# Layer two's first unit begun inside layer one's tail, with expert sets, gathers and D's share of x moved

### What does this kernel compute?

```python
x = L0_attn_x
xn = _layernorm(x, axis=-1)
s = _L0_attn_ref(xn, ...)          # linear attention, 16 heads of 64, gated
g = _silu(_L0_ffn_ref(xn, ...))    # 8 experts, top 2, and a shared one
x = x + s * g
xn = _layernorm(x, axis=-1)
s = _L1_attn_ref(xn, ...)          # below, once forward and once on the flipped sequence
g = _silu(_L1_ffn_ref(xn, ...))    # 4 experts, top 1, residual and layer norm
x = x + s * g

def _mamba2(x, in_w, conv_w, conv_b, dt_bias, A_log, Dp, norm_w, out_w):
    zxbcdt = x @ in_w.T
    ...
    dt = jax.nn.softplus(zxbcdt[..., D_INNER + CONV_DIM:] + dt_bias)
    xBC = jax.nn.silu(_dconv(xBC, conv_w, conv_b))      # causal, 4 taps
    ...
    y = _ssd(dt, A, xh, Bm, Cm) + Dp[None, None, :, None] * xh
    y = y.reshape(Bsz, L, D_INNER) * jax.nn.silu(z)
    y = y * jax.lax.rsqrt(jnp.mean(y * y, -1, keepdims=True) + EPS) * norm_w
    return y @ out_w.T
```

### Which lines change?

Unit 0's convolution, B and C, and gate input are made between the early places and the last group's turn; layer one's last turns and copies (last_group) follow them, on each engine. Unit 0's scan and weights come ahead of the late places and the tile table on VectorE, and its scaled x ahead of the late scatters on GpSimd. The names of the first unit get PSUM banks that layer one's last jobs don't use. The expert sets are in steps 1, 3, 5, 7 and 9. GpSimd issues 6, 4, 4 and 2 gathers in units 12 to 15, and each result is made in the first step in which its sum and its rows are there. For units 12 to 15 D's share of x is made by ScalarE in eight activations of 128x64, in place of one multiply of 128x512 on GpSimd.

```diff
-    return names
+    last = names.pop()
+    while len(names) % NB != names.index(("early",)) % NB:
+        names.append(HELD)
+    return names + [last]
 
 
...
 ROWS = B * T
+SKIP_ACT = 12
 GATHER_AT = 12
-GATHERS = 2
+GATHERS = (3, 2, 2, 1)
 OUT_TILES = sorted(range(NT), key=lambda t: max(UNITS.index((0, t)), UNITS.index((1, NT - 1 - t))))
 HALF_U = NU // 2
 ROOTS = [(range(2), range(NT // 2))] + [(range(d, d + 1), range(c, c + 1)) for d, c in UNITS[HALF_U:]]
...
 def eh_at(u):
-    return [(u - 0) // 2] if u % 2 == 0 and 0 <= (u - 0) // 2 < NQ1 else []
+    return [u // 2] if u % 2 and 0 <= u // 2 < NQ1 else []
 
 
...
 def gathers_at(u):
-    return OUT_TILES[GATHERS * (u - GATHER_AT):GATHERS * (u - GATHER_AT + 1)] if u >= GATHER_AT else []
+    z = u - GATHER_AT
+    return OUT_TILES[sum(GATHERS[:z]):sum(GATHERS[:z + 1])] if z >= 0 else []
+
+
+def results_at(u):
+    step = lambda n, t: max(HALF_U + 2 + n, next(s for s in range(NU) if t in gathers_at(s)) + 1)
+    return [t for n, t in enumerate(OUT_TILES) if step(n, t) == u]
 
 
...
 
-    names = conv_names(0) + [("z", 0), ("sums",), ("pos1",), ("L", 0, 0), ("L", 0, 1)] + unit_names(0) + conv_names(1)
+
+    first = attention_jobs()
+    used = {first.index(name) % NB for name in [("attn", G - 1), ("early",), ("x2f", G - 1), ("x2r", G - 1), ("dt", G - 1)]}
+    names = []
+    for name in conv_names(0) + [("z", 0)]:
+        while len(names) % NB in used:
+            names.append(HELD)
+        names.append(name)
+    names += [("tr", 0), ("bt", 0), ("sums",), ("pos1",), ("L", 0, 0), ("L", 0, 1), ("G", 0, 0), ("G", 0, 1)] + conv_names(1)
     for u in range(NU):
         names += [("y", u, 0), ("y", u, 1)]
         if UNITS[u][1] < NT - 1:
...
+                def last_group():
+                    x2_jobs(G - 1)
+                    dt_job(G - 1)
+
+                return last_group
 
 
...
                 full0(dve, "early")
                 place_tokens(dve, then, 0, NEARLY, psum0("early"), keep_early, by_expert(64), cum_early[:, :, :], by_token(128),
                              region[:, :], lambda m: taken0(m, "early"), lambda: done0(dve, "early")).then_inc(pos1_ready, 1)
-                dt_copies(G - 1)
+                return lambda: dt_copies(G - 1)
+
+
+            def early_left(eng):
+
+                full0(eng, "attn", G - 1)
 
 
...
                     pe.wait_ge(mamba_loaded, 96)
                     conv_jobs(0)
                     z_job(0)
+                    last_group()
+                    first_left(pe)
+                    turn_x(0)
+                    bc_products(0)
                     pe.wait_ge(a_ready, 1)
                     o = open1(pe, "sums")
                     pe.matmul(o[:, 0:NDT], causal[:, :], flat_dt(r_dt), start=True, stop=True)
...
                     filled1(pe.matmul(o[:, 64:64 + E1 * GT], ones[:, :], picks, start=True, stop=True), "pos1")
                     pe.wait_ge(decays_ready, 1)
                     L_jobs(0)
-                    turn_x(0)
-                    bc_products(0)
                     conv_jobs(1)
                     pe.wait_ge(experts_loaded, 64)
                     pe.wait_ge(outw_ready, 1)
...
 
                 @block.scalar
                 def _(act):
-                    first_scalar(act)
-                    first_left(act)
-
-                    act.wait_ge(alog_ready, 1)
-                    act.activation(expA[:, :, :], alog[:, :, :], ACT.Exp).then_inc(expA_ready, 1)
...
-                    act.wait_ge(mamba_loaded, 96)
+                    last_group = first_scalar(act)
 
                     def bc(u):
                         d, k = UNITS[u][0], u % 2
...
+
+                    def skip_x(u):
+                        d, k = UNITS[u][0], u % 2
+                        act.wait_ge(xD_ready, u)
+                        act.wait_ge(sum_ready, u - 1)
+                        done1(act, "tr", u)
+                        for b in range(B):
+                            for h in range(MH):
+                                r = slice(h * HD, (h + 1) * HD)
+                                m = act.activation(xD[:, k, b, r], xtok[:, k, b, r], ACT.Copy, scale=dskip2[:, d, b, h:h + 1])
+                        m.then_inc(xD_ready, 1)
 
                     def put_y(u):
...
                             tokens(u + 1)
+                            if u + 1 >= SKIP_ACT:
+                                skip_x(u + 1)
                         for q in fin_at(u):
                             last_silu(q)
...
+                    early_left(act)
+                    act.wait_ge(mamba_loaded, 96)
                     bc(0)
                     z_silu(0)
+                    last_group()
                     x_silu(0)
+                    first_left(act)
+                    act.wait_ge(alog_ready, 1)
+                    act.activation(expA[:, :, :], alog[:, :, :], ACT.Exp).then_inc(expA_ready, 1)
...
                     tokens(0)
...
 
+                    early_left(pool)
                     for h in range(MH):
                         m = pool.tensor_copy(ident4[:, h, :], ident[:, :])
                     m.then_inc(ident4_ready, 1)
+                    early_scatters()
+                    first_left(pool)
                     pool.memset(zero4[:, :], 0.0)
                     pool.memset(eps_b[:, :], 1e-5).then_inc(eps_ready, 1)
+                    pool.wait_ge(decays_ready, 1)
+                    scale_x(0)
                     pool.wait_ge(pos1_ready, 2)
                     for n in range(NEARLY, NTT):
                         scatter(n)
-                    pool.wait_ge(decays_ready, 1)
-                    scale_x(0)
                     pool.wait_ge(skip_ready, 1)
                     skip_x(0)
                     done1(pool, "sums")
...
                                 decay(u + 1)
                             scale_x(u + 1)
                         gated(u)
-                        if u + 1 < NU:
+                        if u + 1 < min(NU, SKIP_ACT):
                             skip_x(u + 1)
                         for n in roots_at(u):
...
                             for z in range(2):
                                 pool.wait_ge(g_stored[z], 16 * len(range(z, NQ1, 2)))
                         for t in gathers_at(u):
-                            gather(t)
+                            gather(t, u - GATHER_AT)
                     for n in roots_at(NU):
                         roots(n)
 
 
                 @block.vector
                 def _(dve):
-                    first_vector(dve)
...
+                    early_left(dve)
+                    dve.wait_ge(mamba_loaded, 96)
+                    conv(0)
+                    last_group()
+                    first_left(dve)
                     decays()
                     for b in range(B):
                         m = dve.tensor_copy(dskip2[:, :, b, :], dskip[:, :, :])
                     m.then_inc(skip_ready, 1)
-                    dve.wait_ge(mamba_loaded, 96)
-                    conv(0)
-                    places1()
-                    tile_table()
                     dve.wait_ge(ident4_ready, 1)
                     scans(0)
                     weights(0)
+                    places1()
+                    tile_table()
                     dve.wait_ge(experts_loaded, 64)
                     done1(dve, "sums")
                     for u in range(NU):
...
                             collect(q)
                         for t in out_at(u):
                             combined(t)
-                        for t in gathers_at(u - 1):
+                        for t in results_at(u):
                             result(t)
-                    for t in out_at(NU) + out_at(NU + 1):
-                        combined(t)
-                    for t in gathers_at(NU - 1):
-                        result(t)
+                    for u in range(NU, NU + 2):
+                        for t in out_at(u):
+                            combined(t)
+                        for t in results_at(u):
+                            result(t)
 
 
 def layouts(i):
```

More of the change, by code:

```diff
@@ L855, in first_tensor @@
                 filled0(pe.matmul(o[:, 64:64 + E1 * NEARLY], ones[:, :], picks, start=True, stop=True), "early")
-                x2_jobs(G - 1)
-                dt_job(G - 1)
+                def last_group():
+                    x2_jobs(G - 1)
+                    dt_job(G - 1)
+                return last_group
             def first_scalar(act):
@@ L967, in first_scalar @@
                 oT_copy(G - 1, NP - 1)
-                x2_copies(G - 1)
+                return lambda: x2_copies(G - 1)
             def first_gpsimd(pool):
@@ L1055, in first_gpsimd, with early_scatters @@
                 root(var2_ready, rstd2_ready, G, slice((G - 1) * GT, G * GT))
[L1056 to L1060, removed]
+                def early_scatters():
+                    pool.wait_ge(zero1_filled, 16)
+                    pool.wait_ge(pos1_ready, 1)
```

(46 more changed lines are left out.)

### Where does the old version spend its time?

One profiled execution on the slowest core, in us unless ns is written; L12 is line 12 of the kernel. 1 busy time (PEld: TensorE's weight loads), 2 busy tenths in 40 slices (PEclk: granted clock), 3 DMA queues, 4 the chain that ended last, 5 costly groups with the idle time before them and its releaser, 6 DMA issues. The chain is left out here.

```text
span 676.5 us, 15941 instructions
## 1 busy us (share of the span) xinstructions
PE 619.1 (92%) x6020; PEld 500.9 (74%) x6020; DVE 428.9 (63%) x1159; ACT 329.5 (49%) x794; POOL 276.9 (41%) x298
## 2 busy tenths in 40 slices
PE   4997999999999999999999999776999999999854
PEld 2546997469999548999845988664788888878744
DVE  6279950664432275443059867659688888899963
ACT  3563334754343664444575352144776966844320
POOL 3000288501011001011044463456485685886883
PEclk9899999999999999999999999966999999999987
DMA  8930241205677003675013010021512201000111
GB/s 262 302 91 1 59 164 44 70 1 148 199 217 221 1 1 93 215 208 160 13 32 122 18 33 16 2 59 47 158 30 82 80 23 38 17 13 2 36 43 48
DMA packets 49035, 57.04 MB, mean 84 GB/s; under 512 B 5824, under 2 KB 38592, under 8 KB 48960
## 3 DMA queue, kind: packets, MB, share of 16 engines
q1 hardware_dynamic: 45888, 49.73, 24.6%
q0 software_dynamic: 3072, 6.30, 3.1%
HBM read 41.26 MB, written 14.75 MB: 83 GB/s over the span
## 5 line engine op out<-in xcount | busy, mean ns | idle before, releaser
L1026 POOL TENSOR_TENSOR og_g<-o_g,gate 128x512 f32<-128x512 f32 x32 | 40.7, 1272 | 256.2 <-DVE o_g L1209 143.3
L894 ACT ACTIVATE hT<-bank,we 128x128 f32<-128x128 f32 x156 | 45.1, 386 | 77.5 <-PE bank L765 77.5
L656 PE MATMUL bank<-xT,wqkv 128*128 128x512 f32 x128 | 62.7, 613 | 0.0
L1314 DVE TENSOR_SCALAR ebuf<-ebuf 128x512 f32<-128x512 f32 x64 | 28.2, 441 | 53.5 <-ACT ebuf L954 53.5
L1224 DVE TENSOR_TENSOR obuf<-bank,we 128x128 f32<-128x128 f32 x39 | 11.2, 287 | 72.3 <-PE bank L775 72.3
L1178 DVE TENSOR_TENSOR sm<-bank,causal 128x512 f32<-128x512 f32 x64 | 41.1, 683 | 17.7 <-PE bank L674 17.7
L954 ACT ACTIVATE ebuf<-bank 128x512 f32<-128x512 f32 x64 | 38.0, 598 | 25.6 <-PE bank L656 22.2
L985 POOL DMA_INDIRECT xn<-eo_sorted,posi x32 | 31.9, 997 | 30.3 <-DMA eo_sorted<-obuf 21.4
L775 PE MATMUL bank<-we,hT 128*128 128x128 f32 x312 | 43.3, 282 | 0.0
L765 PE MATMUL bank<-xTr_all,we 128*128 128x128 f32 x312 | 41.2, 275 | 0.0
L656 PEld LDWEIGHTS bank<-xT,wqkv 128*128 128x128 f32 x128 | 23.2, 193 | 23.3 <-issue 22.6
(11 more groups left out here) (322 smaller groups left out, 1551.3 us busy)
## 6 DMA issues: line engine op xcount, KB each, us to landing
we<-in_we SPq DMA_DIRECT2D x39, 578.0 KB, 4.0
w<-in_we SPq DMA_DIRECT2D x19, 258.0 KB, 3.1
xs_sorted<-zero_t SPq DMA_DIRECT2D x1, 4096.0 KB, 27.1
xs_sorted<-zero_t SPq DMA_DIRECT2D x1, 2496.0 KB, 13.6
eo_sorted<-obuf SPq DMA_DIRECT2D x39, 64.0 KB, 3.8
xTr_all<-xs_sorted SPq DMA_DIRECT2D x9, 256.0 KB, 3.9
wqkv<-in_w_qkv SPq DMA_DIRECT2D x2, 768.0 KB, 8.4
xr<-xs_sorted SPq DMA_DIRECT2D x19, 64.0 KB, 1.8
```

What stands on the lines that cost most here:

```text
L656: filled0(pe.matmul(o[:, :], wqkv[:, c:c + P], xT[:, g, :], start=True, stop=True), "qk", g, j)
L894: m = act.activation(hT[:, t % 2, i, :], psum0("eh", t)[:, i * P:(i + 1) * P], ACT.Gelu, bias=bias[:, i:i + 1])
L1026: pool.tensor_tensor(og_g[:, :, :], o_g[:, :, :], gate[:, :, p * P:(p + 1) * P], ALU.mult).then_inc(og_ready, 1)
```

### How fast was the old version?

| what | value |
|---|---|
| median of 3 runs | 679.42 us (678.75 to 680.98) |
| the profiled execution | 678.28 us, its span 676.5 us |
| TensorE matmul busy | 619.1 us, 92% of the span |
| VectorE busy | 428.9 us, 63% |
| ScalarE busy | 329.5 us, 49% |
| GpSimd busy | 276.9 us, 41% |
| mean granted clock of TensorE | 0.966 of full speed |

### What happened to the run time?

About level: a run takes 0.38% less time than it did.

The changed kernel takes 676.76 us in the median of 7 runs (676.23 to 677.74); the kernel before took 678.96 us beside it (7 runs, 678.10 to 681.07). The ratio is 0.9962, with a 95% interval of 0.9947 to 0.9976: faster by 0.38%, some 2.6 us, where 7.3 us had been forecast. The profiled execution took 676.76 us, with a span of 675.0 us.

A forecast was written before the change was run, and what follows sets the result against it. TensorE was taken to wait for others at the seam between the layers and for the last roots in the tail. 679.4 - 5.0 (seam) - 2.3 (tail) = 672.1 us, range 667.0 to 677.0.

The forecast's parts named there:

- the first unit's start: Seam between the layers: first y product of layer two near 461.6 us instead of 470.04, 8.4 us earlier.
- 3.4 us of new idle, so 5.0 us remain: Seam: places and table delay the second unit's convolution, and no expert set fills the first step; 5.0 us gain kept.
- TensorE was busy 10.00 of 10 us: Layer two after the seam: TensorE has no idle time there, so the early start's 5.0 us is carried on.
- moving the expert sets by a step costs it nothing: Layer two's steps: shifting the expert sets by one step costs busy TensorE nothing.
- The tail: End of the kernel, where TensorE waits 2.83 us for the last roots: 2.3 us net gain.
- two gathers fewer before the last roots: Tail, GpSimd: two gathers fewer, at 0.96 + 0.30 us, take 2.5 us from the path.
- one multiply and add behind the last output: Tail, behind the last output: one multiply and add falls away, gaining 0.8 us.
- VectorE's wait for six gathers: Two steps earlier in the tail: VectorE waits for six gathers instead of four, delaying the last convolution.
- ScalarE's share of the skip: Tail: frees GpSimd about 1 us a unit, paying for most of the delay from VectorE waiting for six gathers.
- The forecast's rival: Seam and tail: six gathers hold VectorE, ScalarE's 32 scalings delay copies, seam gap eats early start; 682 us, slower 0.06.

### Why was the prediction right about the sign and wrong about the size?

The main cause of the 2.6 us that were measured is that ScalarE makes the skip (D's share of x) in the last four units: with that alone put back on GpSimd, the changed kernel took 680.66 us beside 680.06 for the kernel before (ratio 1.0013 instead of 0.9962, so some 3.5 us). What this part brings on the kernel before by itself was not run. The early begin, the largest part of the change and of the forecast (5.0 of 7.3 us), is worth nothing that can be measured: with it taken out and the rest kept, the ratio was 0.9958. The kernel before with nothing but the expert sets moved to the odd steps gave 1.0012.

**Right: the first unit's start.** Forecast was 8.4 us earlier, from the end of the early scatters and one multiply; measured are 7.85 us (462.19 for 470.04 us).

**Wrong, the first failed step: "3.4 us of new idle, so 5.0 us remain".** Nothing remained. Unit 1's y product starts at 477.52 us with the early begin, and at 477.46 and 477.42 us in two kernels that have the odd sets but begin unit 0 in the old order. The forecast put 3.4 us of new idle time on late places and tile table, about 6 us, ahead of the second unit's convolution; TensorE idled 5.11 us behind that convolution, for a PSUM bank that it frees. Filling VectorE's idle time of 4.67 us brought that convolution forward by 1.42 us only (467.38 us, and 468.80 with the odd sets alone): VectorE then waited 2.04 us for TensorE's decay products, and places and table took 7.60 us instead of 6.16, as some of them now ran beside GpSimd's multiplies (one scan 1.35 us instead of 0.19). So the term was mis-sized, 3.4 for 5.11 us. Beside it the clock was put at nothing: in the 7.5 us up to unit 1's y product TensorE had a granted clock of 0.60, where the kernel with the odd sets alone has 1.00, and the products from the wait to that y took some 2.9 us longer. 5.11 and 2.9 are 8.0 us, all of the early start. With the wait alone, an estimate from these numbers, 7.85 - 5.11 = 2.7 us would have been left. That TensorE was busy 10.00 of 10 us sixty microseconds later said nothing about a gain that is lost before the second unit's y product.

**Wrong, the second failed step: "moving the expert sets by a step costs it nothing".** It gains at one end and costs at the other. At the seam a first step without a set lets unit 1 follow unit 0 after 7.22 us instead of 13.51. Nine steps on, the move brings the fourth set's root behind the first roots of the gated rows on GpSimd, which is the collision: 2.91 us of power function ahead of the 1.00 us that ScalarE waits for. ScalarE stood 3.15 us, and the next unit's x copy behind the waiting instruction started at 583.72 us, though VectorE had finished its input at 581.48; TensorE idled 2.1 us before its next two groups of products, and in two of the five profiles with the collision it then ran the set's product at a lower clock (5.49 and 4.34 us instead of 2.94 to 3.14). That ScalarE and VectorE take their instructions strictly first in, first out, and GpSimd so on each of its cores, is also what the Trainium skill says, in "TensorE: Matmul & The Clock Gate", section "Architectural detail: the array is 16× 32×32, not 1× 128×128"; the trace agrees, with the copy that started 2.24 us after its input was done. With the odd sets alone the two effects cancel (136.12 us from unit 0's y product to unit 11's, 136.06 before; 133.02 without the collision). With the first roots a step later the collision is gone, and the changed kernel took 675.46 us (0.9934); without the early begin too it took 672.66 us (0.9925). The timed gain of that move is 1.9 and 2.2 us, with intervals that overlap; that the collision costs time is shown in the traces (a step of 14.3 to 17.2 us for 12.6), its mean price is less sure.

**The tail: near the forecast in size, but by luck.** The forecast was 2.3 us: 2.5 for two gathers fewer before the last roots, 0.8 for one multiply and add behind the last output, less VectorE's wait for six gathers, most of which ScalarE's share of the skip was to pay for. From unit 11's y product to the end the profiles show 70.40 us before and 67.45 after, 2.95 us, of which 1.5 are the clock of the last output product (2.03 us for 3.52); with the same tail and that product at half clock, two other profiles show 68.50 and 68.94 us. But with gathers 4, 4, 4, 4 in place of 6, 4, 4, 2 the time was the same (ratio 0.9971, and 0.9962 with the uneven ones): the wait before the last roots did fall from 2.83 to 0.30 us, and VectorE's wait for six gathers gave that back, with the last unit's convolution at 643.30 us instead of 640.54. The one multiply and add fell away with either split, and no run prices it by itself. ScalarE's skip, which was to pay for that wait, is the gain itself: 1.9 us up to the last y product and 1.4 us behind it, where in the kernel with the skip back on GpSimd its multiplies stand ahead of the gathers and the roots.

**The forecast's rival** (the six gathers hold VectorE, the gap at the seam eats the early start, 682 us) was half true: the gap ate the early start, and the six gathers cost about what the two fewer at the end gave; it was the skip on ScalarE, counted there as a cost, that kept the kernel from standing level with the one before. What stays open is the clock near 590 us: profiles with the same collision show a step of 14.3 us when the clock held and of 15.86 and 17.22 us when it fell, and which of the timed runs had it isn't seen.

### What carries over to other kernels?

An early start of one stage is worth what the next stage's latest input lets through: follow it to the next two or three consumers, and look for the buffer that must be freed by work which was moved behind. When periodic work is shifted by a step, lay its chain over every other periodic chain on the same in-order engine, at the far end as well as the near one. And where an engine issues gathers that others wait for, a 1 us operation ahead of them in its order can be worth more than the number of gathers.

### What did the runs show of the hardware?

- A power function on GpSimd over 128x16 took 2.91 us and over 128x4 1.00 us, against 1.04 us for a multiply of 128x512: the one over 128x16 has few elements and is still GpSimd's longest operation in its step.
- A multiply or addition of two 128x256 operands on VectorE took 0.41 to 0.43 us alone and 0.77 to 1.38 us while GpSimd ran operations of 128x512; the scan of 128x16 at the seam took 1.35 us beside such a multiply, and 0.19 us before the change. The Trainium skill says, in "GPSIMD Engine Reference", section "1. Specifications", that GpSimd's SBUF interfaces are shared with VectorE and that instructions with two SBUF inputs contend; the trace agrees, with the 0.77 to 1.38 us above.
- A wait of 5.11 us was followed by TensorE products at about half speed (the decay products 1.11 us for four instead of 0.52, the convolution's 2.11 us instead of 1.15), so that wait and slower products cost 8.0 us; near 590 us an expert set's product took 2.94 us in three profiles and 5.49 us in another, at a granted clock of 0.50, behind the same idle time of 2.07 to 2.09 us.
